# Reordering VectorE's instructions in the attention layer of a two-layer graph network

## The chip, the cores and the metric

The kernel runs on one core of one Trainium2 chip. The metric is the device time of one execution in microseconds. Before the change it is 2242.12 us, the median of 3 runs (2240.82 to 2243.56).

## The reference, cut to what matters

A graph of 6250 nodes with 128 features and 106250 directed edges, sorted by destination, goes through two residual layers. The first is a degree-normalised graph convolution. The second, the one the change touches, is attention with 8 heads of 16 features over the edges:

```
src, tgt = h[rows], h[cols]                     # one row per edge
q, k, v = src @ Wq.T + bq, tgt @ Wk.T + bk, tgt @ Wv.T + bv
att      = einsum('ehd,ehd->eh', q, k) / sqrt(16)
exp_att  = exp(clip(att, -10, 10))
att_sum  = segment_sum(exp_att, rows)           # per source node
out      = segment_sum(exp_att / (att_sum[rows] + 1e-8) * v, rows)
out      = layernorm(out + h) * gamma + beta    # then added to x
```

## The kernel before, in words

The first part of the program sorts the edges into tiles of 128 and runs the convolution. The second edge layer follows. Its unit is a tile of 128 edges that all have their source node in one bucket of 128 nodes; four tiles are a quad, and four quads (numbered 0 to 3) are a pass. The loop runs over passes. The kernel goes through 216 quads, so 54 passes. The numerator and the denominator of the softmax are accumulated together, 128 + 8 columns per node, and divided at the end.

For one quad the engines do this, each ahead of or behind the others by a fixed number of quads:

- SyncE loads the source indices of the quad, spread over all partitions. ScalarE turns them into a transposed one-hot matrix in two steps, `distance` (|index - lane|, L1490) and `hot_of_src` (1 - that, cut at zero, L1499).
- GpSimd fetches the key and value rows of quads 0, 1 and 2 by four indirect DMAs each (L1343). It waits for `msg_ready[u]`, since a quad's row buffer is free when its values have been used. Quad 3 holds tiles whose rows come from a few neighbouring buckets; its rows are made without a fetch: VectorE makes three one-hots (`hots_of_low`, L1367), TensorE multiplies them with the keys and values in SBUF (`fill`, L1566), and ScalarE copies the result (`copy_filled`, L1481).
- TensorE expands the queries to edges (`expand`, L1542, into one of two PSUM buffers).
- VectorE multiplies queries and keys (`products`, L1377), sums over the 16 features of a head (`scores`, L1383), clips (`clip`, L1389). ScalarE takes the exponential (L1524). VectorE multiplies the values by it (`values`, L1395).
- TensorE sums the messages of each tile by source node with a one-hot matrix (`sums`, L1553) that VectorE made (`one_hot`, L1357). VectorE adds each of a quad's four results to the accumulator (`add_sums`, L1412), one tile after another, because two tiles may have the same bucket.

The order of VectorE's work is written out by hand in `run_pass` (L1415 on). In the body for quad u it does the values of quad u-1, the products, scores and clip of quad u, the one-hots of quad u+2, and the four sums of quad u-2. With u = 2 the three one-hots of `hots_of_low` for the next pass come as well. TensorE's order in the same step is `sums(u)`, one fourth of `fill`, `expand(u+2)`; the fill of step u = 1 is the first that reads the new `hot_low`. At its loop's top VectorE's sequencer reads the 16 bucket numbers of the pass from a table in SBUF (the TENSOR_LOAD of `pass_tab`, L82), and TensorE's reads its own 20.

Two waits matter. Before the second, third and fourth sum of a quad VectorE's sequencer waits until the preceding sum is done:

```
if k > 0:
    v.wait_ge(tile_added, i * (QUADS * (QUAD - 1)) + u * (QUAD - 1) + k)
```

That wait stands on the instruction that sets up the address (the ISA row of L1412), ahead of the addition itself. And `values` waits for `w_ready[u]`, the exponential of the same quad.

Of the kernel before, what the change touches and what calls it, by code (L numbers as in the profile page):

```python
# [46 lines left out]
QUADS = 4  # L47
# [15 lines left out]
def build(nc, x_in, src_in, dst_in, src_by_lane_in, dst_by_lane_in, dst_rows_in, w0_in, b0_in, wqkv_in, bqkv_in, gamma_in, beta_in,  # L63
# [22 lines left out]
    with ctx:  # L86
# [1176 lines left out]
        with ExitStack() as c4, nc.Block() as block:  # L1263
# [38 lines left out]
            def of_pass(engine, i, part):  # L1302

                return loads(engine, pass_tab[0:1, ds(i, 1), part].rearrange("p i k -> p (i k)"), NB - 1)

            def columns(i, u):
                return ds(i * FETCHED + u * QUAD, QUAD) if u < QUADS - 1 else ds(ST + i * QUAD, QUAD)
# [41 lines left out]
            def _(v):  # L1349
# [5 lines left out]
                def one_hot(i, u):  # L1355

                    nc.vector.tensor_tensor(hot[:, u, :, :],  # L1357
                                            iota[:, 1:P + 1].unsqueeze(1).to_broadcast([P, QUAD, P]),
                                            src_t[:, columns(i, u)].unsqueeze(2).to_broadcast([P, QUAD, P]),
                                            ALU.is_equal).then_inc(hot_ready[u], 1)  # L1360

                def hots_of_low(i):

                    v.wait_ge(low_in, (i + 1) * 16)
                    v.wait_ge(fill_done, i * QUAD)
                    for w in range(WINDOWS):
                        last = nc.vector.tensor_scalar(hot_low[:, w, :], from_low, lanes[:, w:w + 1], None, ALU.is_equal)  # L1367
                    last.then_inc(hot_low_ready, 1)

                def products(i, u):  # L1370

                    if u < QUADS - 1:
                        v.wait_ge(rows_in[u], (i + 1) * (16 * QUAD))
                    else:
                        v.wait_ge(filled, (i + 1) * 2)
                    v.wait_ge(q_ready[u], i + 1)
                    nc.vector.tensor_tensor(prod[:, u % 2, :, :], ps_q[u % 2][:, :, :], rows[:, u, :, 0:D],  # L1377
                                            ALU.mult).then_inc(prod_done[u], 1)

                def scores(i, u):  # L1380

                    v.wait_ge(prod_done[u], i + 2)
                    nc.vector.tensor_reduce(att[:, u % 2, :], prod[:, u % 2, :, :].rearrange("p t (h c) -> p (t h) c", c=HD),  # L1383
                                            AX.X, ALU.add).then_inc(att_done, 1)

                def clip(i, u):

                    v.wait_ge(att_done, i * QUADS + u + 1)
                    nc.vector.tensor_scalar(attc[:, u % 2, :], att[:, u % 2, :], -40.0, 40.0, ALU.max, ALU.min)\  # L1389
                        .then_inc(clip_done[u], 1)  # L1390

                def values(i, u):

                    v.wait_ge(w_ready[u], i + 1)
                    nc.vector.tensor_tensor(  # L1395
                        msg[:, u, :, 0:D].rearrange("p t (h c) -> p t h c", c=HD),
                        rows[:, u, :, D:2 * D].rearrange("p t (h c) -> p t h c", c=HD),
                        msg[:, u, :, D:MSG].unsqueeze(3).to_broadcast([P, QUAD, HEADS, HD]),
                        ALU.mult).then_inc(msg_ready[u], 1)

                def add_sums(i, u, k, b):

                    if k == 0:
                        v.wait_ge(sum_done[u], i + 1)

                    if k > 0:
                        v.wait_ge(tile_added, i * (QUADS * (QUAD - 1)) + u * (QUAD - 1) + k)
                    elif u > 0:
                        v.wait_ge(acc_done[u - 1], i + 2)
                    else:  # L1410
                        v.wait_ge(acc_done[QUADS - 1], i + 1)
                    nc.vector.tensor_tensor(acc[:, ds(b, 1), :], acc[:, ds(b, 1), :],  # L1412
                                            ps_m[u % 2][k // 2][:, k % 2:k % 2 + 1, 0:MSG],
                                            ALU.add).then_inc(tile_added if k < QUAD - 1 else acc_done[u], 1)

                def run_pass(i, begun):


                    buckets = of_pass(mybir.EngineType.DVE, i, slice(0 if begun else 2 * QUAD, GROUP))
                    for u in range(QUADS):  # L1420
                        def tile_sums(k):
                            if u >= 2:
                                add_sums(i, u - 2, k, buckets[(u if begun else u - 2) * QUAD + k])
                            elif begun:
                                add_sums(i - 1, u + 2, k, buckets[u * QUAD + k])

                        if u > 0:
                            values(i, u - 1)
                        elif begun:
                            values(i - 1, QUADS - 1)  # L1430
                        tile_sums(0)
                        products(i, u)
                        tile_sums(1)
                        if u == 2:
                            hots_of_low(i + 1)
                        scores(i, u)
                        tile_sums(2)
                        clip(i, u)
                        one_hot(i if u < 2 else i + 1, (u + 2) % QUADS)
                        tile_sums(3)  # L1440

                nc.vector.tensor_scalar(minus_lane[:, :], lane[:, :], -1.0, -1.0, ALU.mult, ALU.add).then_inc(lane_set, 1)
# [5 lines left out]
                one_hot(0, 0)  # L1448
                one_hot(0, 1)
                run_pass(0, False)  # L1450
                with v.If(passes_of(mybir.EngineType.DVE) > 1):
                    passes = passes_of(mybir.EngineType.DVE)
                    with v.Fori(1, passes) as i:
                        run_pass(i, True)
# [321 lines left out]
```

## Time and profile before

| | |
|---|---|
| median of 3 runs | 2242.12 us (2240.82 to 2243.56) |
| the profiled execution: its own time, its span | 2244.36 us, 2242.7 us |
| VectorE, busy share of the span | 82% |
| TensorE matmul, weight load | 71%, 58% |
| GpSimd | 70% |
| ScalarE | 56% |
| mean granted TensorE clock, share of full speed | 0.888 |

The second edge layer is the part from about 1290 to 2185 us of the span. The busy shares are means over a program with very different stages, so the questions below are put to that part alone. Instructions of one engine overlap at their ends: VectorE's 0.68 us instructions follow each other by about 0.60 us, and its 0.28 us additions are followed after 0.20 us. The distance from start to start is what a reordering trades in.

### The profile page before, as it was taken

How to read it: one execution, taken by the hardware profiler on the slowest of the kernel's cores; microseconds unless marked ns; L12 is line 12 of the kernel's file. 1: busy time of each engine (PE TensorE's matmuls, PEld its weight loads, DVE VectorE, ACT ScalarE, POOL GpSimd, SP SyncE). 2: the span in 40 equal slices, each digit the busy share in tenths (PEclk: the TensorE clock that was granted, in tenths of full speed). 3: DMA queues.
4: the chain of work that ended last, by engine and by line, in shares of the span. 5: the costliest groups of instructions: out<-in, count | busy, mean ns of one | idle time of the engine just before them, and what ended most of it. 6: DMA issues, size and time to landing. Idle time of an engine off the chain costs nothing. (4 is left out here: it accounts for less than half of the span.)

```text
span 2242.7 us, 43519 instructions
## 1 busy us (share of the span) xinstructions
PE 1602.9 (71%) x10081; PEld 1308.0 (58%) x10082; DVE 1846.0 (82%) x5013; ACT 1264.5 (56%) x3328; POOL 1559.1 (70%) x1570
## 2 busy tenths in 40 slices
PE   5534436877777888778787677888878888788880
PEld 4434434555554565555656477777777777777770
DVE  9998998877766787766668588889888998888986
ACT  8744446977777587777765444444444444444443
POOL 0067777777777777777763377777777777777756
PEclk7856677998989888898898799999999999999995
DMA  4022221222111122112111766666666666666653
GB/s 137 24 78 53 53 53 51 51 53 52 52 51 52 53 52 53 51 51 53 52 48 37 225 174 170 174 175 170 180 175 172 180 174 179 173 169 174 173 150 57
DMA packets 227713, 238.29 MB, mean 106 GB/s; under 512 B 32381, under 2 KB 189565, under 8 KB 227557
## 3 DMA queue, kind: packets, MB, share of 16 engines
q0 software_dynamic: 59984, 143.85, 23.9%
q1 hardware_dynamic: 138133, 79.45, 13.5%
q10 hardware_dynamic: 29568, 14.68, 2.9%
q8 instruction: 9, 0.15, 0.0%
q14 instruction: 19, 0.16, 0.0%
HBM read 219.25 MB, written 18.62 MB: 106 GB/s over the span
## 5 line engine op out<-in xcount | busy, mean ns | idle before, releaser
L303 POOL DMA_INDIRECT rows<-y_tab,idx x832 | 797.0, 958 | 308.7 <-issue 308.1
L1343 POOL DMA_INDIRECT x<-kv_tab,kv_idx x648 | 690.0, 1065 | 223.4 <-issue 167.4
L783 ACT ACTIVATE sort_v<-sort_t,staged,minus 128x128 f16<-128x128 f16 x914 | 360.6, 480 | 114.7 <-PE ps_sort L875 112.9
L1566 PE MATMUL ps_kv<-kv_s,hot_low 128*128 x1314 | 329.2, 387 | 86.5 <-DVE hot_low L1367 85.7
L622 DVE TENSOR_SCALAR sort_v<-iota_h,staged 128x128 f16<-128x128 f16 x748 | 249.2, 333 | 157.8 <-PE ps_sort L875 157.4
L875 PE MATMUL ps_sort<-sort_hi,sort_v 128*128 128x496 f16 x1662 | 361.6, 375 | 0.4 <-ACT sort_v L783 0.4
L833 PE MATMUL ps_sum<-rows,hot 128*128 128x128 f32 x1664 | 251.0, 315 | 145.7 <-DMA rows<-y_tab,idx 101.2
L833 PEld LDWEIGHTS ps_sum<-rows,hot 128*128 128x128 f32 x1664 | 242.8, 230 | 159.5 <-issue 81.1
L775 ACT ACTIVATE sort_t<-iota_h,minus 128x128 f16<-128x128 f16 x831 | 250.9, 387 | 103.7 <-DVE minus L614 103.7
L1553 PE MATMUL ps_m<-msg,x 128*128 128x136 f32 x1728 | 244.5, 284 | 89.0 <-issue 88.6
L1566 PEld LDWEIGHTS ps_kv<-kv_s,hot_low 128*128 128x128 f32 x1314 | 235.3, 192 | 120.9 <-issue 97.5
L833 PE MATMUL ps_more<-rows,more_hot 128*128 128x128 f32 x768 | 150.8, 377 | 183.7 <-DMA rows<-y_tab,idx 105.9
L624 DVE TENSOR_SCALAR sort_hi<-iota_h,staged 128x496 f16<-128x496 f16 x831 | 281.8, 347 | 0.0
L1553 PEld LDWEIGHTS ps_m<-msg,x 128*128 128x128 f32 x1728 | 215.9, 191 | 106.8 <-issue 74.8
L875 PEld LDWEIGHTS ps_sort<-sort_hi,sort_v 128*128 128x128 f16 x1662 | 164.0, 99 | 175.1 <-issue 5.2
L833 PEld LDWEIGHTS ps_more<-rows,more_hot 128*128 128x128 f32 x768 | 140.9, 283 | 197.5 <-issue 197.0
L1542 PEld LDWEIGHTS ps_q<-q,by_tile 128*128 128x128 f32 x1744 | 234.4, 196 | 24.6 <-issue 12.8
L1412 DVE TENSOR_TENSOR acc<-acc,ps_m 128x136 f32 x864 | 246.2, 285 | 1.0 <-DVE acc L1412 0.3
L1542 PE MATMUL ps_q<-q,by_tile 128*128 x1744 | 235.0, 279 | 12.5 <-ACT by_tile L1499 12.5
L1524 ACT ACTIVATE msg<-attc 128x32 f32<-128x32 f32 x216 | 49.5, 229 | 300.9 <-DVE attc L1389 300.9
L1499 ACT ACTIVATE by_tile<-ps_off 128x512 f32<-128x512 f32 x218 | 129.9, 596 | 137.5 <-PE ps_q L1542 137.2
L1377 DVE TENSOR_TENSOR by_tile<-ps_q,x 128x512 f32<-128x512 f32 x216 | 148.9, 689 | 58.5 <-PE ps_q L1542 41.0
(291 smaller groups left out, 2161.2 us busy)
## 6 DMA issues: line engine op xcount, KB each, us to landing
weights<-tile_tab SPq DMA_DIRECT2D x110, 256.0 KB
x<-tile_tab SPq DMA_DIRECT2D x109, 256.0 KB
weights<-tile_tab ACTq DMA_DIRECT2D x56, 256.0 KB, 3.9
rows<-y_tab,idx POOLq DMA_INDIRECT x832
x<-kv_tab,kv_idx POOLq DMA_INDIRECT x648
kv_tab<-kv_s SPq DMA_DIRECT2D x12, 512.0 KB, 3.2
x<-x_in SPq DMA_DIRECT2D x1, 3328.0 KB, 13.0
out<-x SPq DMA_DIRECT2D x12, 256.0 KB, 3.3
```

Of the source, the lines that this page charges most:

```text
L303: pool.indirect_dma_start(out=rows[:, k * SPAN + n, :], out_offset=None, in_=y_tab, in_offset=bass.IndirectOffsetOnAxis(ap=idx[:, k, n:n + ...
L622: nc.vector.tensor_scalar(sort_v2[:, k % 2, m, :], iota_h[:, 0:P], staged[:, LO, c:c + 1], staged[:, V2, c:c + 1], ALU.is_equal, ALU.mult)
L624: last = nc.vector.tensor_scalar(sort_hi[:, k % 2, m, 0:WIDTH[part]], iota_h[:, 0:WIDTH[part]], staged[:, HI, c:c + 1], None, ALU.is_equal)
L775: last = nc.scalar.activation(sort_t[:, k % 2, m, :], iota_h[:, 0:P], ACT.Abs, bias=minus[:, LO, k * SORTS + m:k * SORTS + m + 1])
L783: last = nc.scalar.activation(to[:, k % 2, m, :], sort_t[:, k % 2, m, :], ACT.Relu, bias=staged[:, v, c:c + 1], scale=minus[:, v, c:c + 1])
L833: last = nc.tensor.matmul(ps[:, 0:D], hots[:, n, :], rows[:, k * SPAN + n, :], start=n == 0, stop=n == SPAN - 1)
L875: last = nc.tensor.matmul(ps[:, 0:w], values[:, k % 2, m, :], sort_hi[:, k % 2, m, 0:w], start=False, stop=False)
L1343: pool.indirect_dma_start(out=rows[:, u, k, :], out_offset=None, in_=kv_tab, in_offset=bass.IndirectOffsetOnAxis(ap=idx[:, u, k:k + 1], ax ...
L1412: nc.vector.tensor_tensor(acc[:, ds(b, 1), :], acc[:, ds(b, 1), :], ps_m[u % 2][k // 2][:, k % 2:k % 2 + 1, 0:MSG], ALU.add).then_inc(tile ...
L1542: last = nc.tensor.matmul(ps_q[u % 2][:, k, :], hotT[:, u % 2, k, :], q[:, ds(buckets[k], 1), :], start=True, stop=True)
L1553: last = nc.tensor.matmul(ps_m[u % 2][k // 2][:, k % 2, 0:MSG], hot[:, u, k, :], msg[:, u, k, :], start=True, stop=True)
L1566: last = nc.tensor.matmul(ps_kv[:, k % 2, :], hot_low[:, w, k * P:(k + 1) * P], kv_s[:, ds(low + w, 1), :], start=w == 0, stop=w == WINDOW ...
```

## The change

In the body for quad u, VectorE makes the one-hots of quad u+2 directly behind the products. The second sum moves from behind the products to behind the scores, and the third from ahead of the clip to behind it, directly in front of the fourth. Nothing is added or removed.

```
                         tile_sums(0)
                         products(i, u)
-                        tile_sums(1)
+                        one_hot(i if u < 2 else i + 1, (u + 2) % QUADS)
                         if u == 2:
                             hots_of_low(i + 1)
                         scores(i, u)
+                        tile_sums(1)
+                        clip(i, u)
                         tile_sums(2)
-                        clip(i, u)
-                        one_hot(i if u < 2 else i + 1, (u + 2) % QUADS)
                         tile_sums(3)
```

VectorE, step u = 2 of the repeated pass, from the products to the scores, before (`x<-iota,src_t` is the one-hot, `acc` a sum; a REGISTER_ALU or ISA row is the sequencer's):

```order
L1377 TENSOR_TENSOR by_tile<-ps_q0,x 128x512
L1407 REGISTER_ALU
L1412 ISA
L1412 TENSOR_TENSOR acc<-acc,ps_m00 128x136
L1364 REGISTER_ALU
L1365 REGISTER_ALU
L1367 TENSOR_SCALAR hot_low<-weights,window_lanes 128x512 x3
L1383 TENSOR_REDUCE att<-by_tile 128x32
```

The same place after the change:

```order
L1377 TENSOR_TENSOR by_tile<-ps_q0,x 128x512
L1357 ISA
L1357 TENSOR_TENSOR x<-iota,src_t 128x512
L1364 REGISTER_ALU
L1365 REGISTER_ALU
L1367 TENSOR_SCALAR hot_low<-weights,window_lanes 128x512 x3
L1383 TENSOR_REDUCE att<-by_tile 128x32
```

Ahead of the three one-hots of `hot_low` there is now a 128x512 instruction where a 128x136 one stood.

VectorE, the end of step u = 3 up to the loop's branch (L1453), before:

```order
L1383 TENSOR_REDUCE att<-by_tile 128x32
L1407 REGISTER_ALU
L1412 ISA
L1412 TENSOR_TENSOR acc<-acc,ps_m11 128x136
L1388 REGISTER_ALU
L1389 TENSOR_SCALAR attc<-att 128x32
L1357 ISA
L1357 TENSOR_TENSOR x<-iota,src_t 128x512
L1407 REGISTER_ALU
L1412 ISA
L1412 TENSOR_TENSOR acc<-acc,ps_m11 128x136
L1453 REGISTER_ALU
```

The same place after the change:

```order
L1383 TENSOR_REDUCE att<-by_tile 128x32
L1407 REGISTER_ALU
L1412 ISA
L1412 TENSOR_TENSOR acc<-acc,ps_m10 128x136
L1388 REGISTER_ALU
L1389 TENSOR_SCALAR attc<-att 128x32
L1407 REGISTER_ALU
L1412 ISA
L1412 TENSOR_TENSOR acc<-acc,ps_m11 128x136
L1407 REGISTER_ALU
L1412 ISA
L1412 TENSOR_TENSOR acc<-acc,ps_m11 128x136
```

The third and the fourth sum of a quad now stand side by side, with only the clip between the second and the third, and the fourth is the last instruction ahead of the loop's branch.

## Rows read from the trace of the kernel before

**Rows 1.** Windows view: convolution, then second edge layer; per engine busy us, clock.

```profile
60.00:1278.00 1218.00, 841.33 (x4877) 615.08 (x4877) 950.77 (x2684) 807.70 (x2196) 832.39 (x876) 0.84 0.21 58
1290.00:2185.00 895.00, 720.11 (x4741) 656.37 (x4739) 795.56 (x2097) 381.94 (x918) 681.43 (x640) 0.99 0.66 172
```

**Rows 2.** Timeline of VectorE, one pass: start us, length us, instruction, idle before.

```profile
1605.11 0.69 DVE L1395 TENSOR_TENSOR msg<-x,msg 128x512 f32<-128x512 f32 x1 [0.81 <-issue]
1605.92 0.68 DVE L1377 TENSOR_TENSOR by_tile<-ps_q,x 128x512 f32<-128x512 f32 x1
...
1606.72 0.68 DVE L1383 TENSOR_REDUCE att<-by_tile 128x32 f32<-128x512 f32 x1
1607.32 0.28 DVE L1412 TENSOR_TENSOR acc<-acc,ps_m 128x136 f32 x1
1607.53 0.35 DVE L1389 TENSOR_SCALAR attc<-att 128x32 f32<-128x32 f32 x1
1607.61 0.68 DVE L1357 TENSOR_TENSOR x<-iota,src_t 128x512 f32<-128x512 f32 x1
...
1608.42 0.68 DVE L1395 TENSOR_TENSOR msg<-x,msg 128x512 f32<-128x512 f32 x1
...
1609.36 0.69 DVE L1377 TENSOR_TENSOR by_tile<-ps_q,x 128x512 f32<-128x512 f32 x1
...
1613.20 0.69 DVE L1377 TENSOR_TENSOR by_tile<-ps_q,x 128x512 f32<-128x512 f32 x1 [0.45 <-PE ps_q L1542]
...
1614.01 1.27 DVE L1367 TENSOR_SCALAR hot_low<-weights,window_lanes 128x512 f32<-128x512 f32 x3
...
1616.89 0.68 DVE L1395 TENSOR_TENSOR msg<-x,msg 128x512 f32<-128x512 f32 x1
...
1618.08 0.69 DVE L1377 TENSOR_TENSOR by_tile<-ps_q,x 128x512 f32<-128x512 f32 x1 [0.30 <-PE ps_q L1542]
...
1619.48 0.28 DVE L1412 TENSOR_TENSOR acc<-acc,ps_m 128x136 f32 x1
...
1621.48 0.69 DVE L1395 TENSOR_TENSOR msg<-x,msg 128x512 f32<-128x512 f32 x1 [0.82 <-issue]
```

**Rows 3.** Timeline of TensorE in the same pass.

```profile
1605.90 1.17 PE L1553 MATMUL ps_m<-msg,x 128*128 128x136 f32 x8 [1.19 <-issue]
...
1609.74 1.17 PE L1553 MATMUL ps_m<-msg,x 128*128 128x136 f32 x8 [0.49 <-issue]
...
1615.52 1.56 PE L1566 MATMUL ps_kv<-kv_s,hot_low 128*128 x6 [1.50 <-DVE hot_low L1367]
```

**Rows 4.** Timeline of VectorE behind the loop: four sums in a row.

```profile
2185.44 1.61 DVE L1412 TENSOR_TENSOR acc<-acc,ps_m 128x136 f32 x4
```

**Rows 5.** Source view of L82, 1619 to 1621.7 us: VectorE's sequencer (DVEq).

```profile
L82 DVEq TENSOR_LOAD <-pass_tab x1: 1104/1104/1104, 1620.3 to 1620.3; - x1
```

**Rows 6.** Timeline of ScalarE: the exponential behind the clip of 1607.53.

```profile
1607.91 0.23 ACT L1524 ACTIVATE msg<-attc 128x32 f32<-128x32 f32 x1 [0.93 <-DVE attc L1389]
```

**Rows 7.** Timeline of TensorE: the first fill with new `hot_low`, two other passes.

```profile
1366.53 2.77 PE L1566 MATMUL ps_kv<-kv_s,hot_low 128*128 x6 [1.93 <-DVE hot_low L1367]
...
1665.21 1.56 PE L1566 MATMUL ps_kv<-kv_s,hot_low 128*128 x6 [2.08 <-DVE hot_low L1367]
```

**Rows 8.** Windows view, inside the first of these passes: the clock is third from the end.

```profile
1366.70:1370.10 3.40, 3.40 (x11) 2.87 (x12) 2.15 (x7) 0.94 (x3) 2.48 (x4) 0.50 0.37 108
```

**Rows 9.** Timeline of VectorE behind that fill: values of quad 2, products of quad 3.

```profile
1367.96 0.68 DVE L1395 TENSOR_TENSOR msg<-x,msg 128x512 f32<-128x512 f32 x1
...
1370.76 0.69 DVE L1377 TENSOR_TENSOR by_tile<-ps_q,x 128x512 f32<-128x512 f32 x1 [1.91 <-PE ps_q L1542]
```

**Rows 10.** Lines view, 1290 to 2185 us, GpSimd: its gathers and idle time.

```profile
L1343 POOL DMA_INDIRECT x<-kv_tab,kv_idx x640 | 681.6, 1065 | 201.6 <-issue 165.2 <-DVE msg L1395 36.0 <-ACT kv_idx L1475 0.3
```

**Rows 11.** Source view of L1343: min, median and max of a gather in ns.

```profile
L1343 POOL DMA_INDIRECT x<-kv_tab,kv_idx x648: 942/949/1602, 1279.0 to 2171.7; - x162
```

**Rows 12.** Lines view, 1290 to 2185 us: the products.

```profile
L1377 DVE TENSOR_TENSOR by_tile<-ps_q,x 128x512 f32<-128x512 f32 x215 | 148.2, 689 | 53.3 <-PE ps_q L1542 41.0 <-DMA x<-kv_tab,kv_idx 9.5
```

More of the change, by code:

```diff
@@ L1432, in run_pass @@
                         products(i, u)
-                        tile_sums(1)
+                        one_hot(i if u < 2 else i + 1, (u + 2) % QUADS)
                         if u == 2:
@@ L1436, in run_pass @@
                         scores(i, u)
+                        tile_sums(1)
+                        clip(i, u)
                         tile_sums(2)
-                        clip(i, u)
-                        one_hot(i if u < 2 else i + 1, (u + 2) % QUADS)
                         tile_sums(3)
```

## The prediction

> **What bounds the kernel now.** I began with the windows view. The change touches only the second edge layer, 1290 to 2185 us: 895 us for 54 passes, 16.6 us each. There no engine is full: VectorE's instructions cover 796 us, but they overlap at their ends; TensorE has 720, GpSimd 681, ScalarE 382 [rows 1]. So the order of events within a pass has to be followed. The timeline of VectorE gives it, from one `values` at the loop's top to the next: 1605.11 to 1621.48, or 16.37 us [rows 2]. Of 52 passes laid side by side 44 are within 0.15 us of that. P, V and L below are the starts of `products`, `values` and the three `hot_low` one-hots, with the number of the quad they work on.
>
> The pass is closed by three stretches [rows 2]:
> - V3 1605.11 to P2 1613.20, 8.09 us. P1 and P2 start just behind a TensorE `expand`; P2 is idle for 0.45 us first. TensorE itself had sat 0.49 us ahead of the sums of quad 0, at the top of its own loop [rows 3], so it sets this stretch, with VectorE close behind.
> - P2 to P3, 1613.20 to 1618.08, 4.88 us. L starts at 1614.01; TensorE, idle for 1.50 us, starts the fill at 1615.52 [rows 3], then expands, and P3 follows after 0.30 us of idle time. The path is VectorE to L, then TensorE.
> - P3 to the next V3, 1621.48, 3.40 us. All VectorE, 0.82 us of it idle by "issue". The sequencer's read of the pass table starts at 1620.3 and takes 1.10 us [rows 5]: V3 starts right when it ends, at 1621.4. The read can't begin before the fourth sum has been handed over, and that waits for the third, which starts at 1619.48. So V3 comes 2.00 us after the start of the third sum of the last quad, whatever stands between them.
>
> **What the change costs, part by part.** From start to start VectorE needs 0.60 us for products, scores, one-hot or values, 0.20 for a sum, 0.08 for a clip [rows 2] (scores 1606.72, sum 1607.32, clip 1607.53, one-hot 1607.61).
>
> *Three sums behind one another.* Four sums in a row, each waiting for the one before, take 1.61 us [rows 4]. Less the last one's own 0.28 that is three steps of 0.44 us. Before, something longer or the clip and a one-hot stood between two sums, and each cost 0.20. Now the second starts 1.81 us after the products (three times 0.60), the clip 0.20 later, the third 0.44 after the second, the fourth 0.44 after that, and `values` may follow 0.20 later: products to values 2.89 us instead of 2.50 (1605.92 to 1608.42). That is +0.39 in each quad, all of it sequencer wait that nothing fills.
>
> The Trainium skill, page "VectorE: DVE Perf Modes", section "The DRAIN you can't avoid", says that chaining VectorE instructions through semaphores costs nothing beyond the drain they pay anyway. By that rule a sum would still step by 0.20 us and this +0.39 would be nought; it is a rival below. The trace disagrees: 0.44 against 0.20 [rows 2, 4].
>
> *The exponential.* Clip is now 2.01 us behind the products instead of 1.61. A clip that ran 0.35 us ended at 1607.88, the exponential ran from 1607.91 to 1608.14 [rows 6]: 0.61 us from the clip's start. 2.01 + 0.61 is 2.62, below 2.89. So the wait of `values` for it stays hidden, with 0.27 us to spare; if a clip is held 0.3 us longer, that cover is gone.
>
> *V3 to P2.* By VectorE alone: 0.81 (V3 to P0), 2.89, 0.81, 2.89, 0.81 = 8.21 us. That overtakes TensorE's 8.09: +0.12. Bounds: 0 if a step were only 0.38, and +0.39 if TensorE's sums of quad 0 hung on V0. They start 1.32 after V0 (1608.42 to 1609.74), 0.64 after its end [rows 2, 3], while at other steps they follow by about 0.1; I take them as held by the loop's top, so no.
>
> *P2 to P3.* The one-hot in front of L replaces a sum: 0.60 for 0.20, so L, the fill and P3 come 0.40 later: 5.28 us. VectorE's own road, 0.60 + 0.60 + 1.20 + 0.60 + 0.20 + 0.24 + 0.44 + 0.20 + 0.81 = 4.89, is shorter. From below +0.40 has no discount; from above, a gather that holds the three up adds up to 0.2.
>
> *P3 to V3.* Here the wait between the sums meets the loop's top. The second sum starts at P3 + 1.81, the third at + 2.25, and V3 2.00 us after the third: 4.25 instead of 3.40, +0.85. The one-hot used to run while the sequencer read the table; it no longer does. The least it can be is +0.39, if the read hid its part after all.
>
> *Sum.* 8.21 + 5.28 + 4.25 = 17.74 us for a pass of 16.37, +1.37 (the bounds together: from 0.79 to 1.84). Times 54 is +74 us. The early one-hots buy nothing: none of these three roads waits for them.
>
> **What TensorE's clock makes of it.** The granted clock is at its full level nearly all through this layer, but in five passes it fell to 0.50 (the 1.2 GHz level) just after TensorE had idled for `hot_low`: 1.93 us idle, then 3.40 us at 0.50 [rows 7, 8], the fill at 2.77 us instead of 1.56. V2 to P3 took 2.80 us there instead of 1.19 [rows 2, 9]: such a fall costs 1.6 us. Of seven fills behind 1.87 to 2.17 us of idle time, four met the fall (the first is in rows 7) and three did not (2.08 us, the second row there); of 47 behind 1.65 us or less only one did, with a late P1 ahead of it. In the convolution, where TensorE is busy 841 of 1218 us (69%), the mean clock is 0.84, in this layer (80%) 0.99 [rows 1].
>
> After the change TensorE idles longer in two places. At the top of the pass it waits for V3: now 1.19 us [rows 3], then 1.19 + 0.85 = 2.04. At `hot_low`: the fill starts 2.72 us after P2, the sums of quad 1 before it end 1.1 after it, 1.64 us, plus 0.2 just ahead of those sums: 1.84 against 1.50 in all. Both lie where falls were seen in more than half of the cases. A fall at the loop's top delays P1 by the 1.7 us that half clock loses in 3.4 us, less 0.26 of slack (P1 comes 4.25 after V3 by TensorE, 4.51 by VectorE now): 1.4 us. I take 3 passes in 4 for that one and 3 in 5 for the other (that pass is late already, and a slowed TensorE idles less): 0.75 x 1.4 + 0.6 x 1.6 = 2.0 us a pass, 109 us in all; the five falls paid today, 8 us, go off. That leaves +101 us. The bounds are 0 (as many falls as now) and both in each pass, 54 x 3.0 - 8 = +154.
>
> **The time.** 74 + 101 = +175 on the profiled execution's own 2244.4 us (span 2242.7 and 1.7 around it) is 2419; that execution ran 2.2 us above the median of the runs, so 2417 us.
>
> **The rivals.**
> 1. *The order's cost without the clock's.* Same 17.74 us pass, but falls stay rare: 2242 + 74 = 2316 us (2285 to 2341 by the bounds of the sum). For it: three of the seven long idle stretches passed unharmed. Against it: a 2.04 us stretch would come in each pass.
> 2. *Sums without a step of their own* (the skill's rule above). Only L's 0.40 is left, +22 us: 2264. Against it rows 4.
> 3. *The gain.* The pass is set by GpSimd: 12 gathers of 1.065 us and 12 gaps of 0.315 (681.6 and 201.6 us over 640) make 16.6 us, the pass itself [rows 10]. An undisturbed gather takes 0.95 [rows 11], so 1.4 us a pass are collisions, with VectorE's instructions it seems. Were this the bound, VectorE's new waits would be free, and where the new order avoids half of the collisions the pass is 0.7 shorter: 54 x 0.7 = 38, 2204 us. It decides if `products` wait for rows in most quads. Against it: products wait 9.5 us for rows in the whole layer and 41.0 us for TensorE [rows 12], and the three stretches close at 16.37 without GpSimd. I think it fills its time because it has nothing to wait for.
> 4. *Nothing measurable*, both effects cancelling: no mechanism for it but 3 in part.
> 5. *Worse than forecast*: both falls nearly always and clips or L held by gathers as well, 2460 us and more.
>
> **How the numbers follow.** Forecast 58%, rival 1 25%, rival 2 5%, rival 3 4%, rival 4 2%, rival 5 6%. What runs of this kernel can tell from no change is about 0.2%, or 4.5 us. Faster: 4%. Same: 2%. Slower: 94%. The range goes down over nearly all of rival 1, whose sum bounds fall on it too, and up to just short of both falls in each pass (2242 + 74 + 154 = 2470): 2295 to 2460 us. The forecast's own is 2360 to 2460.
>
> **What would show it.** Right: the third and fourth sum start 0.44 us behind their forerunners; V3 comes about 4.2 us after P3, its idle time by "issue" still large; L is 1.2 us behind P2; TensorE idles 2.0 us ahead of the sums at its pass's top; the granted clock of the layer drops from 0.99 to about 0.87; gaps for `msg` show on GpSimd. Wrong: sums stepping by 0.2 (rival 2), the layer's clock at 0.97 or more with passes of 17.7 (rival 1), passes under 16.4 with shorter gathers (rival 3).

## The result and the profile after

The changed kernel takes 2380.23 us (median of 4 runs, 2377.46 to 2384.89) against 2242.72 us for the kernel before on the same chip: ratio 1.0623, 95% interval 1.0605 to 1.0640. It is 137.5 us slower; 175 us were forecast, the range held it, and the direction was right. The profiled execution has a span of 2375.8 us, 133.1 us more than before.

All of it lies in the second edge layer. The windows view over the convolution, over the layer, and over three single passes (length, then busy us of TensorE, its weight loads, VectorE, ScalarE and GpSimd, then the clock):

```profile
60.00:1278.00 1218.00, 837.91 (x4877) 609.85 (x4877) 951.95 (x2686) 809.65 (x2200) 831.62 (x877) 0.84 0.22 58
1290.00:2318.00 1028.00, 797.83 (x4740) 712.88 (x4741) 829.94 (x2096) 379.36 (x918) 648.77 (x638) 0.92 0.58 150
1441.74:1459.40 17.66, 13.43 (x88) 12.13 (x88) 15.38 (x39) 7.07 (x17) 10.99 (x12) 1.00 0.58 154
1422.63:1441.74 19.11, 14.88 (x88) 13.36 (x88) 15.47 (x40) 7.00 (x17) 11.27 (x12) 0.91 0.55 146
1477.06:1497.68 20.62, 16.39 (x88) 14.49 (x88) 15.47 (x40) 7.00 (x17) 14.38 (x15) 0.83 0.59 153
```

The convolution is as it was [rows 1]. In the layer, where 44 of 52 passes had been alike, there are now three kinds: 17.66 us at full clock, 19.1 us and 20.6 us with the clock partly at its lower level. Laid side by side they come in groups of five: two of 20.6, one of 19.1, two of 17.7; only two of the eleven groups are one pass shorter, with a single one of 20.6. The mean of 52 is 19.09 us against 16.58.

The 17.66 us pass in VectorE's timeline, which answers to [rows 2]:

```profile
1441.74 0.69 DVE L1395 TENSOR_TENSOR msg<-x,msg 128x512 f32<-128x512 f32 x1 [1.25 <-issue]
...
1442.56 0.68 DVE L1377 TENSOR_TENSOR by_tile<-ps_q,x 128x512 f32<-128x512 f32 x1
1443.16 0.68 DVE L1357 TENSOR_TENSOR x<-iota,src_t 128x512 f32<-128x512 f32 x1
1443.76 0.68 DVE L1383 TENSOR_REDUCE att<-by_tile 128x32 f32<-128x512 f32 x1
1444.35 0.28 DVE L1412 TENSOR_TENSOR acc<-acc,ps_m 128x136 f32 x1
1444.55 0.17 DVE L1389 TENSOR_SCALAR attc<-att 128x32 f32<-128x32 f32 x1
1444.78 0.73 DVE L1412 TENSOR_TENSOR acc<-acc,ps_m 128x136 f32 x2
1445.43 0.68 DVE L1395 TENSOR_TENSOR msg<-x,msg 128x512 f32<-128x512 f32 x1
...
1449.92 0.68 DVE L1377 TENSOR_TENSOR by_tile<-ps_q,x 128x512 f32<-128x512 f32 x1
1450.52 0.68 DVE L1357 TENSOR_TENSOR x<-iota,src_t 128x512 f32<-128x512 f32 x1
1451.12 1.27 DVE L1367 TENSOR_SCALAR hot_low<-weights,window_lanes 128x512 f32<-128x512 f32 x3
...
1455.19 0.69 DVE L1377 TENSOR_TENSOR by_tile<-ps_q,x 128x512 f32<-128x512 f32 x1 [0.31 <-PE ps_q L1542]
...
1457.42 0.74 DVE L1412 TENSOR_TENSOR acc<-acc,ps_m 128x136 f32 x2
1459.40 0.69 DVE L1395 TENSOR_TENSOR msg<-x,msg 128x512 f32<-128x512 f32 x1 [1.24 <-issue]
```

The third and fourth sum of a quad (the `x2` rows) together take 0.74 us and the fourth itself 0.30, so it starts 0.44 us behind the third. Products to values is 2.87 us (1442.56 to 1445.43). V3 to P2 is 8.18 us, P2 to P3 5.27, P3 to V3 4.21. The idle time ahead of V3 is 1.25 us instead of 0.81.

TensorE in a 20.6 us pass, the counterpart of [rows 3, 7]:

```profile
1477.86 1.20 PE L1553 MATMUL ps_m<-msg,x 128*128 128x136 f32 x8 [2.00 <-DVE msg L1395]
1478.86 2.76 PE L1566 MATMUL ps_kv<-kv_s,hot_low 128*128 x6
1481.41 1.47 PE L1542 MATMUL ps_q<-q,by_tile 128*128 x8
...
1486.66 1.17 PE L1553 MATMUL ps_m<-msg,x 128*128 128x136 f32 x8 [0.67 <-DVE msg L1395]
1489.39 2.92 PE L1566 MATMUL ps_kv<-kv_s,hot_low 128*128 x6 [1.57 <-DVE hot_low L1367]
1492.11 1.25 PE L1542 MATMUL ps_q<-q,by_tile 128*128 x8
```

It idles 2.00 us at the pass's top, then the fill takes 2.76 us instead of 1.46; it idles 1.57 us for `hot_low` (and 0.67 ahead of the sums before it), and the next fill takes 2.92. What that does to VectorE, in the same pass:

```profile
1480.75 0.69 DVE L1395 TENSOR_TENSOR msg<-x,msg 128x512 f32<-128x512 f32 x1
...
1482.99 0.69 DVE L1377 TENSOR_TENSOR by_tile<-ps_q,x 128x512 f32<-128x512 f32 x1 [1.34 <-PE ps_q L1542]
...
1490.74 0.68 DVE L1395 TENSOR_TENSOR msg<-x,msg 128x512 f32<-128x512 f32 x1
...
1493.47 0.69 DVE L1377 TENSOR_TENSOR by_tile<-ps_q,x 128x512 f32<-128x512 f32 x1 [1.83 <-PE ps_q L1542]
```

V0 to P1 is 2.24 us instead of 0.81, and V2 to P3 2.73 instead of 1.20. Of the 54 passes 31 have the first delay and 20 the second. The trace's record of the granted clock has just as many stretches at half clock in the layer, 51, of 3.4 us each; the kernel before has five. From here on such a stretch is called a fall.

### The profile page after: what moved, and what is told of

The parts are those of the page before. It is cut to its first block and busy times, and to the rows that moved or that the text cites. A ratio compares the mean times of both kernels' runs of the same rounds, so it can differ in the third digit from the quotient of the medians.

```text
span 2375.8 us, 43519 instructions
## 1 busy us (share of the span) xinstructions
PE 1682.7 (71%) x10081; PEld 1363.3 (57%) x10082; DVE 1881.2 (79%) x5013; ACT 1262.1 (53%) x3328; POOL 1526.2 (64%) x1570
## 5 line engine op out<-in xcount | busy, mean ns | idle before, releaser
L1343 POOL DMA_INDIRECT x<-kv_tab,kv_idx x648 | 659.0, 1017 | 386.2 <-DVE msg L1395 201.9
L1566 PE MATMUL ps_kv<-kv_s,hot_low 128*128 x1314 | 394.8, 445 | 86.1 <-DVE hot_low L1367 85.3
L1553 PE MATMUL ps_m<-msg,x 128*128 128x136 f32 x1728 | 250.6, 289 | 144.7 <-DVE msg L1395 138.8
L1566 PEld LDWEIGHTS ps_kv<-kv_s,hot_low 128*128 128x128 f32 x1314 | 275.5, 224 | 133.5 <-issue 97.1
L1412 DVE TENSOR_TENSOR acc<-acc,ps_m 128x136 f32 x864 | 251.5, 291 | 40.1 <-DVE acc L1412 0.3
L1542 PEld LDWEIGHTS ps_q<-q,by_tile 128*128 128x128 f32 x1744 | 250.6, 206 | 30.9 <-issue 13.0
L1542 PE MATMUL ps_q<-q,by_tile 128*128 x1744 | 244.1, 286 | 12.6 <-ACT by_tile L1499 12.6
```

Source lines behind the costliest of these rows:

```text
L1343: pool.indirect_dma_start(out=rows[:, u, k, :], out_offset=None, in_=kv_tab, in_offset=bass.IndirectOffsetOnAxis(ap=idx[:, u, k:k + 1], ax ...
L1542: last = nc.tensor.matmul(ps_q[u % 2][:, k, :], hotT[:, u % 2, k, :], q[:, ds(buckets[k], 1), :], start=True, stop=True)
L1553: last = nc.tensor.matmul(ps_m[u % 2][k // 2][:, k % 2, 0:MSG], hot[:, u, k, :], msg[:, u, k, :], start=True, stop=True)
L1566: last = nc.tensor.matmul(ps_kv[:, k % 2, :], hot_low[:, w, k * P:(k + 1) * P], kv_s[:, ds(low + w, 1), :], start=w == 0, stop=w == WINDOW ...
```

## The experiments

Theory A, which the first six runs test and the last two use: the loss is the order itself (three stretches grew: by the sums' waits, by the `hot_low` one-hots behind a longer instruction, and at the loop's top) plus what TensorE's clock loses behind the idle stretches that this opens. Its rivals differ from run to run. The kernel before took 2238.47 us beside e1 to e4 and 2237.31 us beside e5 to e8, a little less than the 2242.72 beside the changed kernel. So kernels are compared by their ratios to the kernel before that ran beside them; a hundredth is 22.4 us. P, V and L are the starts named in the prediction, and a road is the chain of work from one of them to the next.

**TensorE kept busy (e1).** In `expand` and `sums` of the changed kernel the matmuls are repeated:

```
+                    for _ in range(2 if u == 0 else 1):      # expand; in sums: 2 if u == 1
                         for k in range(QUAD):
                             last = nc.tensor.matmul(...)
```

> The changed kernel, with TensorE given work in its two long idle stretches: in each pass the eight matmuls that expand quad 0 and the eight that sum quad 1 are issued twice, with the same operands and result. Nobody waits for them while they are repeated, so VectorE's order and its steps stay as in the changed kernel. Theory A (of the +137 us about half is the order itself, half is TensorE's clock falling behind the idle stretches): the idle of about 2.0 us at the pass's top shrinks to about 1.1, the one at hot_low from 1.6 to about 0.7, the granted clock of the layer goes back to 0.99, all passes take 17.7 us, 2242 + 70 - 8 = 2304 us. Theory B (the clock's fall is a symptom, and the passes of 19.1 and 20.6 us are long for a reason on VectorE or GpSimd, say gathers held up): they stay, and with more work on TensorE the time is 2380 us or more.

Measured: 2303.00 us, ratio 1.0286 (1.0268 to 1.0303). All 52 passes take 17.7 us. TensorE at the two places:

```profile
1378.92 1.17 PE L1555 MATMUL ps_m<-msg,x 128*128 128x136 f32 x8 [1.11 <-issue]
1379.92 1.46 PE L1568 MATMUL ps_kv<-kv_s,hot_low 128*128 x6
...
1386.28 2.09 PE L1555 MATMUL ps_m<-msg,x 128*128 128x136 f32 x16 [0.25 <-issue]
1389.02 1.56 PE L1568 MATMUL ps_kv<-kv_s,hot_low 128*128 x6 [0.64 <-DVE hot_low L1367]
```

and the windows view, whose clock is 1.00:

```profile
1290.00:2230.00 940.00, 809.94 (x5521) 740.41 (x5519) 814.66 (x2064) 376.88 (x906) 640.37 (x639) 1.00 0.61 163
```

More work on TensorE makes the kernel faster by 0.0337, 75 us. The record of the clock has no fall left in the layer. Theory B is out: the long passes come from the clock, since VectorE's order is the same and they are gone with the falls. What is left, 64.5 us, is the order's own cost less the falls that the kernel before pays.

**Only the top's stretch filled (e8).** The same with the sums of quad 1 issued once:

```
-                    for _ in range(2 if u == 1 else 1):      # sums
+                    for _ in range(1):
```

> The changed kernel, with only the idle stretch at the pass's top filled: the eight matmuls that expand quad 0 are issued twice, the sums of quad 1 once. It parts the two places of the clock's fall. Theory A: no fall behind the top, P1 0.81 us behind V0 in each pass; behind hot_low TensorE still idles 1.65 us with 0.2 us just ahead of the sums before it, so falls of 1.45 us each stay there, in about two passes of five: 18.3 us a pass, 2331 us (2310 to 2345). If the falls at hot_low only come because the ones at the top have shifted the passes, it ends at 2304 us as with both places filled.

Measured: 2334.10 us, ratio 1.0431 (1.0414 to 1.0448). P1 is 0.81 us behind V0 in each of the passes laid side by side; 16 of 52 take 19.3 us, the others 17.7. In one of the 16:

```profile
1373.24 1.17 PE L1555 MATMUL ps_m<-msg,x 128*128 128x136 f32 x8 [0.26 <-issue]
1375.97 2.75 PE L1568 MATMUL ps_kv<-kv_s,hot_low 128*128 x6 [1.57 <-DVE hot_low L1367]
```

So the place at `hot_low` makes falls of its own, in about one pass of three where I expected two of five; it accounts for 0.0145 or 32 us, and the falls that go when the top is filled for the other 0.0192 or 43 us. Whether the top would make as many without the other place no run shows.

**The old order in the last quad (e2).** In the changed kernel, quad 3 alone goes back (the edit is condensed here):

```
                         products(i, u)
-                        one_hot(...)
+                        tile_sums(1) if u == 3 else one_hot(...)
                         ...
                         scores(i, u)
-                        tile_sums(1)
+                        tile_sums(2 if u == 3 else 1)
                         clip(i, u)
-                        tile_sums(2)
+                        one_hot(...) if u == 3 else tile_sums(2)
                         tile_sums(3)
```

> The changed kernel, but in the last quad of a pass (u = 3) VectorE's old order. This takes away what the change does ahead of the loop's branch. Theory A with the loop's top as I read it (the table can only be read when the third sum is done, so V3 comes 2.0 us after the third sum): P3 to V3 is back to 3.40 us from 4.22, TensorE's idle at the top to 1.2 us, the falls there go, a pass takes 8.20 + 5.26 + 3.40 = 16.9 us, with falls only behind hot_low in few passes 17.1, so 2242 + 54 x 0.7 - 8 = 2272 us (2268 to 2290). Theory C (the sums' extra wait costs its 0.39 us here as in the other quads and the table's read is hidden as before): only 0.4 us a pass comes back, 2380 - 21 = 2359 us.

Measured: 2268.41 us, ratio 1.0136 (1.0119 to 1.0153). P3 to V3 is 3.40 us again:

```profile
1388.10 0.69 DVE L1377 TENSOR_TENSOR by_tile<-ps_q,x 128x512 f32<-128x512 f32 x1 [0.31 <-PE ps_q L1548]
...
1389.50 0.28 DVE L1412 TENSOR_TENSOR acc<-acc,ps_m 128x136 f32 x1
...
1391.50 0.69 DVE L1395 TENSOR_TENSOR msg<-x,msg 128x512 f32<-128x512 f32 x1 [0.82 <-issue]
```

V3 comes 2.00 us behind the third sum, at 1389.50. In the changed kernel the third sum starts at 1457.42 and V3 at 1459.40, 1.98 us behind it. Theory C is out; one quad in four carries 0.0487 of the 0.0623 that the change costs, 109 us: 44 us by its 0.82 us a pass, the rest by falls, of which seven are left in these passes. Passes take 16.85 us, and seven of 52 take 18.6, with V2 to P3 long.

**`hot_low` first (e3).** In the changed kernel:

```
                         products(i, u)
-                        one_hot(i if u < 2 else i + 1, (u + 2) % QUADS)
                         if u == 2:
                             hots_of_low(i + 1)
+                        one_hot(i if u < 2 else i + 1, (u + 2) % QUADS)
```

> The changed kernel, but with u = 2 the three hot_low one-hots stand directly behind the products and the one-hot of the quad behind them, so that the fill gets its input 0.60 us sooner. Theory A: P2 to P3 falls from 5.26 to VectorE's own 4.87 us, TensorE's idle ahead of the fill from 1.65 to 1.05 us, so no fall there; a pass without falls takes 8.20 + 4.87 + 4.22 = 17.3 us, and falls at the loop's top, where TensorE idles 1.75 us, come in a third of the passes or so: 17.9 us, 2322 us (2290 to 2340). Theory D (hot_low is on no path that counts, since VectorE's own road is the long one): no more than 5 us of change from 2380.

Measured: 2285.26 us, ratio 1.0212 (1.0195 to 1.0229). Theory D is out, and A's size is off: the time is below the 2290 to 2340 us that it gave. The pass of 17.34 us is nearly as worked out (P2 to P3 4.95 us against 4.87), but all except the first of the 52 passes are such. TensorE's idle stretches:

```profile
1350.38 1.16 PE L1553 MATMUL ps_m<-msg,x 128*128 128x136 f32 x8 [0.24 <-issue]
1352.59 1.56 PE L1566 MATMUL ps_kv<-kv_s,hot_low 128*128 x6 [1.05 <-DVE hot_low L1367]
...
1360.36 1.17 PE L1553 MATMUL ps_m<-msg,x 128*128 128x136 f32 x8 [1.68 <-issue]
```

With these two stretches there was no fall but for one in the first pass; I had counted on one pass in three.

**The sums alone (e4).** The changed kernel with the one-hot at its old place:

```
                         products(i, u)
-                        one_hot(...)
                         ...
                         clip(i, u)
                         tile_sums(2)
+                        one_hot(...)
                         tile_sums(3)
```

> One half of the change alone: the sums move (second behind the scores, third behind the clip), the one-hot stays between clip and fourth sum. The second and third sum are 0.44 us apart then with only the clip between them, the third and fourth have the one-hot between them. hot_low comes 0.2 us sooner than before. Theory A: products to values 2.65 us instead of 2.50, hidden behind TensorE on the road to P2; P2 to P3 0.2 shorter, 4.68; P3 to V3 = 1.64 + 2.00 = 3.64; a pass of 16.4 us, no more falls than before: 2243 us, no change (2236 to 2256). Theory E (each step of a sum that waits for the one before it costs its 0.24 us in full): 4 x 0.24 = 0.96 us a pass, 2294 us.

Measured: 2238.33 us, ratio 1.0005 (0.9996 to 1.0015): no change, as Theory A had it, and E is out. But the parts are not as I wrote them. Products to values is 2.77 us, not 2.65, and P3 to V3 3.74, not 3.64. The scores now stand directly behind the products whose result they read, and start 0.72 us after them, not 0.60. In the last quad the chained sums do cost, 0.34 us from P3 to V3; `hot_low`, 0.2 us earlier, gives 0.2 back, and the pass of 16.45 us is 0.1 longer than the steady one before. What evens it out is that all but the first of 52 passes are free of falls.

**The one-hots alone (e5).** The kernel before with the one-hot ahead of the second sum:

```
                         products(i, u)
+                        one_hot(i if u < 2 else i + 1, (u + 2) % QUADS)
                         tile_sums(1)
                         ...
                         clip(i, u)
-                        one_hot(i if u < 2 else i + 1, (u + 2) % QUADS)
                         tile_sums(3)
```

> The other half of the change alone: the one-hot of quad u+2 moves from between the clip and the fourth sum to behind the products, ahead of the second sum; the sums stay where they were. Then L comes 1.41 us behind P2 (0.81 before, 1.21 in the changed kernel), and third and fourth sum have only the clip between them, 0.44 apart. Theory A: P2 to P3 is 5.5 us, the third sum of the last quad 2.0 behind P3, so P3 to V3 4.0 us; a pass without falls takes 8.1 + 5.5 + 4.0 = 17.6 us, as in the changed kernel, and TensorE idles 1.8 us at the top and 2.1 us at hot_low, so that the clock falls often: 18.5 to 19.5 us a pass, 2342 to 2396 us. Theory F (the stacked sums carry the loss, the one-hot's place alone is harmless): under 2260 us.

Measured: 2318.53 us, ratio 1.0365 (1.0345 to 1.0385). Theory F is out: the one-hot's place alone carries 0.0365 of the 0.0623, since it moves `hot_low` back and leaves the fourth sum without cover. The sums alone carry nothing. So the remaining 0.0258, 58 us, belongs to neither alone. It isn't in the order's own cost, for the pass without falls is as long here as in the changed kernel, 17.6 us; it is in the falls. Here no pass has one behind the top, where TensorE idles 1.78 us; with the sums moved as well it idles 2.00 us there, and 31 passes have one. Theory A is right in the pass without falls (34 of 52 passes; P3 to V3 3.99) and missed the number of falls again, and with it the time (it gave 2342 to 2396 us): the other 18 passes take 18.5 to 19.2 us, the mean is 18.0. TensorE's stretches were as long as expected:

```profile
1360.27 1.16 PE L1553 MATMUL ps_m<-msg,x 128*128 128x136 f32 x8 [1.78 <-DVE msg L1395]
...
1370.54 1.87 PE L1566 MATMUL ps_kv<-kv_s,hot_low 128*128 x6 [2.12 <-DVE hot_low L1367]
```

**`hot_low` behind the products, in the kernel before (e7).**

```
                         products(i, u)
-                        tile_sums(1)
                         if u == 2:
                             hots_of_low(i + 1)
+                        tile_sums(1)
```

> The kernel before with a smaller edit: with u = 2 the three hot_low one-hots stand directly behind the products, ahead of the second sum. L comes 0.60 instead of 0.81 us behind P2. Theory A: P2 to P3 4.68 us instead of 4.88, a pass of 16.15 us, and with TensorE's idle stretch ahead of the fill at 1.3 instead of 1.5 us the five falls go: (16.58 - 16.15) x 54 = 23 us less, 2215 us (2210 to 2230, the upper end if GpSimd's collisions hold a pass at 16.3 us). Theory G: no change.

Measured: 2218.46 us, ratio 0.9920 (0.9903 to 0.9936). Passes take 16.13 us in the mean, none with a fall. The gain is a fifth of a microsecond from P2 to P3 (4.67 us) in every pass, and five falls fewer.

**`hot_low` ahead of the products, in the kernel before (e6).**

```
+                        if u == 2:
+                            hots_of_low(i + 1)
                         products(i, u)
                         tile_sums(1)
-                        if u == 2:
-                            hots_of_low(i + 1)
```

> The kernel before with one edit: with u = 2 the three hot_low one-hots are made ahead of the products instead of behind the second sum, in the time in which VectorE waits for the expanded queries. Theory A: P2 comes 0.65 us later, but the fill can follow the sums of quad 1 at once, so V1 to P3 is all VectorE: 0.81 + 1.2 + 2.5 + 0.81; a pass by VectorE and TensorE takes 15.5 us and TensorE's clock doesn't fall. Then GpSimd is the limit: 12 gathers of 0.95 and 12 gaps of 0.30 are 15.0 us, plus the collisions that now cost 1.3. So 15.6 to 16.3 us a pass: 2180 to 2225 us, GpSimd without idle waits and the products waiting for rows. Theory G (GpSimd bounds already the kernel before, rival 3 of the prediction): a pass stays at 16.4 us or so, 2230 us or more.

Measured: 2195.76 us, ratio 0.9818 (0.9802 to 0.9834): faster than both kernels, 1.8% below the one before and 7.6% below the changed one (0.9818 / 1.0623). The mean pass is 15.73 us. The three one-hots now lie where VectorE used to wait, and TensorE waits 0.39 us instead of 1.50:

```profile
1326.93 0.29 DVE L1412 TENSOR_TENSOR acc<-acc,ps_m 128x136 f32 x1
1327.13 1.27 DVE L1367 TENSOR_SCALAR hot_low<-weights,window_lanes 128x512 f32<-128x512 f32 x3
1328.32 0.68 DVE L1377 TENSOR_TENSOR by_tile<-ps_q,x 128x512 f32<-128x512 f32 x1
```

```profile
1327.22 1.09 PE L1553 MATMUL ps_m<-msg,x 128*128 128x136 f32 x8
1328.70 1.56 PE L1566 MATMUL ps_kv<-kv_s,hot_low 128*128 x6 [0.39 <-ACT x L1481]
```

The products' waits in this kernel, and GpSimd's gathers (lines view, 1290 to 2150 us):

```profile
L1377 DVE TENSOR_TENSOR by_tile<-ps_q,x 128x512 f32<-128x512 f32 x215 | 147.3, 685 | 15.3 <-DMA x<-kv_tab,kv_idx 13.5
L1343 POOL DMA_INDIRECT x<-kv_tab,kv_idx x639 | 642.9, 1006 | 194.7 <-issue 174.2 <-DVE msg L1395 20.4
```

The products no longer wait for TensorE, only for rows, 13.5 us in all, in 31 of 53 passes; those without such a wait take 15.5 us, as Theory A had it for VectorE and TensorE. So GpSimd now bounds the longer ones.

Did it bound the kernel before (Theory G)? The sum of its gathers and gaps doesn't tell: 12 x (1.006 + 0.305) = 15.7 us is the pass here and 12 x (1.065 + 0.315) the pass before [rows 10], but the gathers got shorter with the order. What tells is e7, where GpSimd has idle time to spare:

```profile
L1343 POOL DMA_INDIRECT x<-kv_tab,kv_idx x628 | 626.4, 997 | 217.1 <-issue 160.3 <-DVE msg L1395 56.8
```

(Lines view of e7, 1303 to 2158 us.) There its gap grows beyond 0.33 us, by a wait for `msg`, in 52 of 53 passes, and V3 to P2, the stretch that ends with the products' wait for rows, still takes 8.03 us against 8.04 in the kernel before (medians). So Theory G is out, though GpSimd had next to no slack in the kernel before: its gap grew beyond 0.33 us in only 6 of 53 passes.

## Why the prediction was right, and where it was off

**The closed pass, right.** The three stretches that were forecast at 8.21 + 5.28 + 4.25 = 17.74 us measure 8.18 + 5.27 + 4.21 = 17.66. That is +1.29 on the steady 16.37, 70 us over 54 passes, where the prediction has 74. The run with TensorE kept busy shows it by itself: 64.5 us (2303.0 less 2238.5) plus the 8 that the kernel before pays for its five falls is 72.

**The sums' step, right.** 0.44 us from the third to the fourth sum, as forecast from [rows 4]; products to values 2.87 against 2.89. The rival that gives a chained sum no extra cost is out: with only `hot_low`'s delay left it would have ended at 2264 us. That was the rule of the Trainium skill ("VectorE: DVE Perf Modes", "The DRAIN you can't avoid"), and for instructions as short as these the measurement decides against it. The wait stands on the instruction that sets up the address, and the trace shows that one 0.04 us behind the end of the sum ahead and the next sum 0.10 us later. Whether the step counts hangs on the road it is on: in the run with the sums alone only the last quad's cost time.

**The exponential, right.** The wait of `values` for it is 3.3 us in the whole layer (lines view after, `values`: 71.3 us idle, 68.0 of it issue).

```profile
L1395 DVE TENSOR_TENSOR msg<-x,msg 128x512 f32<-128x512 f32 x216 | 148.3, 686 | 71.3 <-issue 68.0 <-ACT msg L1524 3.3
```

**V3 to P2, right, the bound excluded.** TensorE's sums of quad 0 start 4.62 us behind V3, as they did before (1605.11 to 1609.74, 4.63), though V0 comes 0.38 us later. In the eight experiments too they start 4.57 to 4.58 us behind V3 (medians), with V0 anywhere from 3.31 to 3.69 us behind it. So they hung on TensorE's own loop top and not on V0; the road is VectorE's now, 8.18 us.

```profile
1446.36 1.16 PE L1553 MATMUL ps_m<-msg,x 128*128 128x136 f32 x8 [0.48 <-DVE msg L1395]
```

(In the pass whose V3 is at 1441.74.)

**The loop's top, right, and the core of the loss.** V3 is 1.98 to 2.00 us behind the third sum in both kernels and in all eight experiments (medians), whether the fourth sum starts 0.9 us behind the third or 0.44; the run with the last quad's old order gave the 0.82 us back.

**The clock, right in mechanism and price, too large in number.** This is the mis-sized term. TensorE idles as forecast, 2.00 us for 2.04 at the top and 1.57 for 1.64 at `hot_low`. Priced at 1.4 us at the top and 1.6 at `hot_low`, the falls measure 1.43 (2.24 less 0.81) and 1.48 (2.68, the mean of the 20, less 1.20). But I took them in 3 of 4 and 3 of 5 passes; they came in 31 and in 20 of 54. So the term is 31 x 1.43 + 20 x 1.48 - 8 = 66 us where the prediction has 101. With 70 that is 136 us, against 133.1 in the profiled spans and 137.5 in the medians; the forecast was 37 us above the latter, and this term is 35 of them. The two experiments that missed, e3 and e5, missed in the same term and direction. The layer's clock is 0.92, where I had written about 0.87. Both shares had been guessed from seven fills behind long idle stretches in the kernel before, and both were too high. What sets the number I can't say from these runs; that the falls follow a pattern of five passes, with two exceptions, speaks against chance.

**The rivals.** The order's cost without the clock's (2316 us) was the closest alternative, and is about what the kernel takes with TensorE busy (1.0286, 2307 us). Sums without a step and a bound by GpSimd are refuted above; that GpSimd had hardly any wait in the kernel before was no sign of a bound. Neither no change nor 2460 us and more came about. In the changed kernel GpSimd waits for VectorE, as forecast:

```profile
L1343 POOL DMA_INDIRECT x<-kv_tab,kv_idx x638 | 649.1, 1017 | 363.6 <-DVE msg L1395 201.9 <-issue 161.6
```

201.9 us against 36.0 [rows 10]. Its gathers are a little shorter, 1.017 us, which is worth nothing when it waits.

## What to carry to other kernels

Before instructions are reordered on a busy engine, close the cycle: find the few stretches between engines that add up to the measured period, and ask of each instruction which stretch it is on. An instruction that nobody waits for (here the one-hots of a quad) belongs behind those that somebody does, and between two that depend on each other; moved the other way it lengthens the road and uncovers the wait. Parts of a change can't be priced one by one: here one half cost nothing alone and 58 us on top of the other. And look at how long TensorE idles in one piece afterwards: half of this loss could be worked out from distances, the other half came from its clock. In the old order, making the input that TensorE waits for in an idle moment of VectorE (e6) took away most of the wait and all of the falls; for the changed order no run shows it.

## What the runs showed of the hardware that was not expected

- Idle stretches of TensorE of 2.0 us, once a pass of 17.7 to 20.6 us, were followed by half clock in 31 of 54 passes; with 1.78 us at the same place (e5) this never came, and with 1.68 us there and 1.05 at the other place (e3) once. Repeating matmuls whose result was there already made the kernel 75 us faster.
- Falls repeat in a pattern: five passes of 20.6, 20.6, 19.1, 17.7, 17.7 us in the changed kernel (nine of eleven groups), a fall in every third pass for most of the layer with the top filled (e8), in every eighth, once every seventh, with the last quad's old order (e2).
- A VectorE instruction that reads the result of the one directly in front of it, through a semaphore, started 0.72 us after it instead of 0.60 (scores behind products, e4), and 0.44 instead of 0.20 (sum behind sum, its wait standing ahead of the set-up of its address).
- The sequencer's read of 16 numbers at the loop's top takes 1.10 us [rows 5], as much as nearly two 128x512 instructions follow each other in. In all ten kernels it started 0.83 to 0.85 us behind the start of the third sum, for whose end the set-up of the fourth waits.
